# Odd graph eighths through the convolution banks, and new slots for the order of the work

**Trace summary.** One profiled execution on the slowest core, in us unless ns is written; L12 is line 12 of the kernel. 1 busy time (PEld: TensorE's weight loads), 2 busy tenths in 40 slices (PEclk: granted clock), 3 DMA queues, 4 the chain that ended last, 5 costly groups with the idle time before them and its releaser, 6 DMA issues.

```text
span 3968.6 us, 113642 instructions
## 1 busy us (share of the span) xinstructions
PE 3607.0 (91%) x45792; PEld 3333.4 (84%) x45792; DVE 3028.6 (76%) x4877; ACT 2424.3 (61%) x4417; POOL 1325.4 (33%) x1012
## 2 busy tenths in 40 slices
PE   5999999999999999999999998999989999998996
PEld 5888888888888888888888888888888888888885
DVE  3678777787777777787778777777778777777786
ACT  3566665666566656666666665665666666665564
POOL 2343334333333334333333333333333333333320
PEclk9999999999999999999999999999999999999997
DMA  7787788777887778777877787778877787778872
GB/s 238 227 265 241 234 249 258 236 242 225 259 258 223 235 236 269 238 245 240 254 249 247 227 264 250 231 232 249 269 220 248 226 263 251 240 233 262 253 216 99
DMA packets 928608, 952.53 MB, mean 240 GB/s; under 512 B 20294, under 2 KB 657195, under 8 KB 928048
## 3 DMA queue, kind: packets, MB, share of 16 engines
q1 hardware_dynamic: 928048, 944.72, 76.2%
HBM read 511.71 MB, written 432.93 MB: 238 GB/s over the span
## 4 chain that ended last, share of the span: by engine, by line
issue 47%; PE 20%; POOL 17%; DVE 7%; DMA 6%; ACT 1%; SPq 1%; POOLq 0%; ACTq 0%; DVEq 0%
POOL x_low L392 7%; POOL x_sum L405 7%; POOL h_low L410 3%; PE ps_inp L757 3%; PE ps_inp L758 3%; PE ps_inp L759 3%; DMA out<-x 3%; PE ps_tr L808 3%; DMA x<-in_x 2%; DVE x L716 2%; PE ps_tr L793 1%; PE ps_m L757 1%; DVE z L662 1%; DVE pool_in L704 1%; DVE pool_in L696 1%
## 5 line engine op out<-in xcount | busy, mean ns | idle before, releaser
L757 PE MATMUL ps_inp<-x_high,rw_high 128*128 128x384 f32 (+1 forms) x3456 | 1194.2, 346 | 187.8 <-ACT inp L448 84.8
L758 PE MATMUL ps_inp<-x_low,rw_high 128*128 128x384 f32 (+1 forms) x3456 | 1149.9, 333 | 0.0
L759 PE MATMUL ps_inp<-x_high,rw_low 128*128 128x384 f32 (+1 forms) x3456 | 1149.0, 332 | 0.0
L392 POOL TENSOR_TENSOR x_low<-x,x_high 128x768 fp32r<-128x768 f32 (+1 forms) x288 | 619.5, 2151 | 1376.3 <-ACT x_high L439 1376.3
L448 ACT ACTIVATE inp<-ps_inp,derived 128x384 f32<-128x384 f32 (+1 forms) x864 | 489.8, 567 | 663.0 <-PE ps_inp L759 644.6
L757 PEld LDWEIGHTS ps_inp<-x_high,rw_high 128*128 128x128 f32 x3456 | 665.2, 192 | 263.9 <-issue 97.7
L636 DVE TENSOR_SCALAR inp<-ps_inp,derived 128x384 f32<-128x384 f32 (+1 forms) x864 | 504.7, 587 | 443.7 <-PE ps_inp L759 419.2
L493 ACT ACTIVATE h<-ps_h,derived 64x136 f32<-64x136 f32 x1536 | 566.3, 369 | 267.9 <-PE ps_h L759 162.3
L410 POOL TENSOR_TENSOR h_low<-h,h_high 128x272 fp32r<-128x272 f32 x384 | 259.2, 680 | 1239.4 <-DVE h_high L681 1239.4
L758 PEld LDWEIGHTS ps_inp<-x_low,rw_high 128*128 128x128 f32 x3456 | 667.1, 193 | 0.0
L759 PEld LDWEIGHTS ps_inp<-x_high,rw_low 128*128 128x128 f32 x3456 | 665.5, 193 | 0.0
(11 more groups left out here) (61 smaller groups left out, 5631.8 us busy)
## 6 DMA issues: line engine op xcount, KB each, us to landing
inpT<-inp_by_row SPq DMA_DIRECT2D x384, 1024.0 KB, 9.2
inp_by_row<-inp SPq DMA_DIRECT2D x480, 576.0 KB, 6.3
x<-in_x SPq DMA_DIRECT2D x96, 748.0 KB, 8.8
out<-x SPq DMA_DIRECT2D x96, 748.0 KB, 9.8
inp_by_row<-inp SPq DMA_DIRECT2D x96, 384.0 KB, 2.9
x<-in_x SPq DMA_DIRECT2D x48, 680.0 KB, 6.5
out<-x SPq DMA_DIRECT2D x48, 680.0 KB, 7.4
inp_by_row<-yT SPq DMA_DIRECT2D x6, 832.0 KB, 8.4
```

The costliest lines, as they stand in the source:

```text
L392: nc.gpsimd.tensor_tensor(chunk(xl[k % 2], k), by_joint(r, k), chunk(xh[k % 2], k).bitcast(F32), ALU.subtract).then_inc(xl_ready, 1)
L757: nc.tensor.matmul(out, w[0], a[0], start=first, stop=False)
L758: nc.tensor.matmul(out, w[0], a[1], start=False, stop=False)
L759: return nc.tensor.matmul(out, w[1], a[0], start=False, stop=last)
```

**Old kernel.**

| what | us |
|---|---|
| time, median of three runs | 3963.87 (3954.35 to 3965.84) |
| the profiled execution, its own time | 3970.37 |
| its span | 3968.6 |
| TensorE matmul busy (PE) | 3607.0 |
| VectorE busy (DVE) | 3028.6 |
| ScalarE busy (ACT) | 2424.3 |
| GpSimd busy (POOL) | 1325.4 |
| one eviction of a first-stage unit, ScalarE / VectorE (mean) | 0.567 / 0.587 |
| one read of an eighth from DRAM, issue to landing (median) | 9.2 |
| mean TensorE clock granted, share of full speed | 0.973 |

**Computes.**

```python
xm = x.mean(axis=2)
def subset(Ai, c1w, c1b, c2w, c2b, c3w, c3b, rw, rb):
    inp = _conv1x1(rw, rb, x)                        # 256 -> 256 channels
    x1 = jnp.einsum('rc,ncv->nrv', c1w, xm) + c1b[:, None]
    x2 = jnp.einsum('rc,ncv->nrv', c2w, xm) + c2b[:, None]
    m = jnp.tanh(x1[:, :, :, None] - x2[:, :, None, :])
    Af = jnp.einsum('or,nruv->nouv', c3w, m) + c3b[:, None, None]
    Af = Af * alpha[0] + Ai[None, None]              # a 17x17 topology per channel
    return jnp.einsum('ncuv,nctv->nctu', Af, inp)    # the graph product
y = jax.vmap(subset)(A, ...).sum(0)
y = jax.nn.relu(gbn_s[:, None, None] * y + gbn_b[:, None, None] + x)
for k, d in enumerate((1, 2)):
    h = jax.nn.relu(br_s1[k] * _conv1x1(br_w1[k], br_b1[k], y) + br_bb1[k])
    outs.append(br_s2[k] * _tconv(h, br_w2[k], br_b2[k], d) + br_bb2[k])
h = _maxpool_t(jax.nn.relu(mp_s1 * _conv1x1(mp_w1, mp_b1, y) + mp_bb1))
outs.append(mp_s2 * h + mp_bb2)
outs.append(p_s * _conv1x1(p_w, p_b, y) + p_bb)
out = jax.nn.relu(jnp.concatenate(outs, axis=1) + x)
```

**Change tried.** Graph products of the eighths 1, 3, 5 and 7 go into the banks `ps_c` and have semaphores of their own (`odd_full`, `odd_taken`); those of the even eighths stay in `ps_tr`. An odd eighth waits until the convolution ahead of it in the same bank has been added, and a convolution until the odd eighth ahead of it has been evicted. Eighths 2 and 3 are in slot 15, 4 and 5 in slot 21. Nearly all slots are other ones, VectorE evicts 12 units of the first stage in place of 18, and `outB` has a wait more. The temporal convolution is still added to x by VectorE. Left out below are the declarations of the new semaphores, a memset of the two banks during setup, the new argument at the call of `s2`, and blank lines.

```diff
@@ -54,45 +54,46 @@
 UPG = 4
 N_TOP = -(-V // UPG)
 TR_S2 = (N_TOP + 1) // 2
-TRB = TR_S2 + NE
-TOP_AT = (2, 2, 4, 4, 7)
-TOP_OUT = (2, 3, 3, 5, 8)
-S2_AT = (11, 13, 15, 17, 17, 20, 23, 25)
-S2_OUT = (11, 13, 16, 17, 18, 21, 23, 26)
-PROJ_AT = 29
-TANH_AT = 35
-MEAN_AT = 24
+TRB = TR_S2 + NE // 2
+TOP_AT = (0, 2, 2, 5, 9)
+TOP_OUT = (1, 2, 2, 5, 9)
+S2_AT = (11, 12, 15, 15, 21, 21, 24, 27)
+S2_OUT = (12, 12, 16, 16, 21, 22, 27, 27)
+PROJ_AT = 27
+TANH_AT = 28
+MEAN_AT = 26
 YR = 3 * QW + V
-YTR_AT = (28, 31, 33, 37, 38, 39, 43, 46)
-ADD_AT = (28, 32, 34, 37, 39, 43, 43, 47)
-YH_AT = (30, 32, 35, 37, 40, 42, 45, 49)
-YL_AT = (31, 34, 36, 39, 41, 44, 46, 50)
-S3H_AT = (32, 36, 38, 40, 43, 45, 48, 51)
-H_AT = (34, 35, 38, 40, 43, 45, 48, 50)
-S3M_AT = (34, 36, 38, 41, 44, 47, 48, 52)
-M_AT = (34, 37, 38, 40, 44, 47, 48, 52)
-HH_AT = (38, 39, 40, 44, 45, 50, 50, 54)
-PL_AT = (34, 37, 39, 42, 45, 46, 50, 54)
-HL_AT = (37, 37, 39, 45, 45, 46, 50, 54)
-CV0_AT = (41, 52, 56)
-CV1_AT = (43, 52, 57)
-CA0_AT = (44, 52, 56)
-CA1_AT = (44, 54, 57)
-OUTA_AT = (46, 58, 58)
-POOL_AT = (43, 52, 53)
-OUTB_AT = (44, 53, 58)
-STORE_AT = (51, 57, 58)
-LOAD_AT = (20, 24, 25)
-XH_AT = (31, 1, 7, 12, 20, 25)
-XL_AT = (34, 1, 7, 16, 21, 27)
-XSUM_AT = (15, 19, 21, 22, 22, 25, 25)
-READ_AT = (4, 4, 5, 12, 15, 17, 17, 21)
+YTR_AT = (28, 30, 33, 36, 37, 41, 42, 47)
+ADD_AT = (28, 32, 33, 37, 37, 42, 43, 47)
+YH_AT = (30, 35, 35, 38, 40, 45, 45, 49)
+YL_AT = (32, 36, 36, 38, 41, 45, 45, 49)
+S3H_AT = (34, 37, 38, 40, 43, 47, 49, 50)
+H_AT = (34, 37, 38, 41, 44, 47, 49, 51)
+S3M_AT = (34, 37, 38, 42, 44, 47, 49, 51)
+M_AT = (36, 36, 39, 43, 46, 47, 50, 52)
+HH_AT = (34, 38, 39, 43, 45, 48, 51, 57)
+PL_AT = (35, 36, 38, 41, 44, 47, 49, 53)
+HL_AT = (34, 38, 42, 43, 48, 48, 51, 54)
+CV0_AT = (45, 49, 58)
+CV1_AT = (42, 52, 59)
+CA0_AT = (44, 51, 59)
+CA1_AT = (41, 53, 58)
+OUTA_AT = (45, 54, 61)
+POOL_AT = (40, 50, 54)
+OUTB_AT = (43, 51, 60)
+STORE_AT = (46, 54, 61)
+LOAD_AT = (12, 21, 25)
+XH_AT = (32, 0, 6, 14, 19, 25)
+XL_AT = (34, 1, 12, 14, 24, 31)
+XSUM_AT = (14, 17, 23, 24, 24, 25, 27)
+READ_AT = (4, 4, 4, 12, 13, 17, 17, 21)
 def at(slots, q):
@@ -101,7 +102,7 @@
-DVE_UNITS = (0, 2, 9, 12, 13, 15, 16, 19, 21, 22, 23, 24, 25, 26, 30, 33, 34, 35)
+DVE_UNITS = (0, 1, 4, 8, 13, 18, 22, 25, 26, 29, 32, 35)
 ACT_UNITS = [q for q in range(NU) if q not in DVE_UNITS]
 ACC = 16 * V
@@ -260,6 +263,14 @@
             return h * NE + (NE * r + e) // RING, (NE * r + e) % RING
+        def odd_before(q):
+            return sum(s <= q for s in S2_AT[1::2])
+        def convs_before(q, br):
+            return sum(s - NU < q for s in (CV1_AT if br else CV0_AT))
         def by_joint(r, k):
             v0, vs = VCH[k]
             return xb[r][:, :, :].rearrange("c b (t v) -> c b v t", v=V)[:, :, v0:v0 + vs, :]
@@ -317,9 +328,11 @@
                         for cb in range(CB):
                             sp.wait_ge(inp_written[i][cb], n * (16 * NV3 // 2) + 16 * NV3 // 2)
-                used = n * TRB + (TR_S2 + e - RING + 1 if e >= RING else e + NE - RING + 1 - NE)
-                if some(used):
-                    sp.wait_ge(tr_full[1], used)
+                m, old = (n, e - RING) if e >= RING else (n - 1, e - RING + NE)
+                if m >= 0 and old % 2:
+                    sp.wait_ge(odd_full[1], m * (NE // 2) + old // 2 + 1)
+                elif m >= 0:
+                    sp.wait_ge(tr_full[1], m * TRB + TR_S2 + old // 2 + 1)
                 slot = eighth(h, r, e)[1]
                 dst = inpT[:, slot, :, :].rearrange("k (g i) t -> k g (i t)", g=4)
                 src = iscr[r, :, :, :].rearrange("k (g e i) t -> k g e (i t)", g=4, e=NE)[:, :, e]
@@ -459,10 +472,13 @@
                 if e == 0 and some(n * NK):
                     act.wait_ge(y_turned, n * NK)
-                act.wait_ge(tr_full[0], n * TRB + TR_S2 + e + 1)
+                if e % 2:
+                    act.wait_ge(odd_full[0], n * (NE // 2) + e // 2 + 1)
+                else:
+                    act.wait_ge(tr_full[0], n * TRB + TR_S2 + e // 2 + 1)
                 nc.scalar.activation(yT[0:YR, 0, :, 4 * e:4 * e + 4],
-                                     ps_tr[0][0:YR, :].rearrange("k (i t) -> k t i", t=T),
-                                     ACT.Copy).then_inc(tr_taken[0], 1)
+                                     (ps_c if e % 2 else ps_tr)[0][0:YR, :].rearrange("k (i t) -> k t i", t=T),
+                                     ACT.Copy).then_inc((odd_taken if e % 2 else tr_taken)[0], 1)
             def tanh(n):
                 act.wait_ge(tr_taken[1], n * TRB + 1)
@@ -510,6 +526,7 @@
             def outB(m, w, buf):
                 cols = cols_of(WIN[w])
                 act.wait_ge(pool_added, m * NW + w + 1)
+                act.wait_ge(p_added, m * NK + NEED[w])
                 nc.scalar.activation(buf[:, 1, cols], buf[:, 1, cols], ACT.Relu,
                                      bias=der[:, D_B:D_B + 1]).then_inc(outB_done, 1)
@@ -646,15 +664,20 @@
             def take_s2(n, e):
                 if e == 0 and some(n * NK):
                     dve.wait_ge(y_turned, n * NK)
-                dve.wait_ge(tr_full[1], n * TRB + TR_S2 + e + 1)
+                if e % 2:
+                    dve.wait_ge(odd_full[1], n * (NE // 2) + e // 2 + 1)
+                else:
+                    dve.wait_ge(tr_full[1], n * TRB + TR_S2 + e // 2 + 1)
                 nc.vector.tensor_copy(yT[0:YR, 1, :, 4 * e:4 * e + 4],
-                                      ps_tr[1][0:YR, :].rearrange("k (i t) -> k t i", t=T)).then_inc(tr_taken[1], 1)
+                                      (ps_c if e % 2 else ps_tr)[1][0:YR, :].rearrange("k (i t) -> k t i", t=T)
+                                      ).then_inc((odd_taken if e % 2 else tr_taken)[1], 1)
             def turn_y(m, k):
                 if k == 0:
                     for i in range(2):
                         dve.wait_ge(tr_taken[i], m * TRB + TRB)
+                        dve.wait_ge(odd_taken[i], m * (NE // 2) + NE // 2)
                 if some(m * NK + k - 1):
                     dve.wait_ge(y_split, m * NK + k - 1)
@@ -795,22 +818,29 @@
                                                start=True, stop=True)
                 ins.then_inc(tr_full[j % 2], 1)
-            def s2(n, h, r, e):
+            def s2(n, h, r, e, q):
                 count, slot = eighth(h, r, e)
+                banks, full = (ps_c, odd_full) if e % 2 else (ps_tr, tr_full)
                 for cb in range(CB):
-                    pe.wait_ge(tr_taken[cb], n * TRB + TR_S2 + e)
+                    if e % 2 == 0:
+                        pe.wait_ge(tr_taken[cb], n * TRB + TR_S2 + e // 2)
+                        continue
+                    if some(n * (NE // 2) + e // 2):
+                        pe.wait_ge(odd_taken[cb], n * (NE // 2) + e // 2)
+                    if some((n - 1) * NW + convs_before(q, cb)):
+                        pe.wait_ge(conv_added[cb], (n - 1) * NW + convs_before(q, cb))
                 pe.wait_ge(inpT_loaded[slot], count * 16 + 16)
                 pe.sem_inc(graph_begun, 1)
                 for i in range(4):
                     for g in range(4):
                         for cb in range(CB):
-                            ins = nc.tensor.matmul(ps_tr[cb][QW * g:QW * g + V, i * T:(i + 1) * T],
+                            ins = nc.tensor.matmul(banks[cb][QW * g:QW * g + V, i * T:(i + 1) * T],
                                                    top[HB * cb:HB * cb + KC, :, QW * g + 4 * e + i],
                                                    inpT[HB * cb:HB * cb + KC, slot, 4 * g + i, :],
                                                    start=True, stop=True)
                             if i == 3 and g == 3:
-                                ins.then_inc(tr_full[cb], 1)
+                                ins.then_inc(full[cb], 1)
             def s3(m, k, blk):
                 if blk == 0:
@@ -826,12 +856,14 @@
                                 (yh[k % 2][:, kb, :], yl[k % 2][:, kb, :]), kb == 0, kb == CB - 1)
                 ins.then_inc(m_full if blk else h_full, 1)
-            def conv(m, w, br):
+            def conv(m, w, br, odd):
                 t0, ts = WIN[w]
                 n = ts * V // 2
                 pe.wait_ge(hl_ready, m * NK + NEED[w])
                 if some(m * NW + w):
                     pe.wait_ge(conv_added[br], m * NW + w)
+                pe.wait_ge(odd_taken[br], odd)
                 for shift in range(SHIFTS):
                     at = PAD + t0 * V // 2 + (shift - 1) * V * (br + 1)
                     part = br * SHIFTS + shift
@@ -854,10 +886,12 @@
                             s3(m, k, 0)
                         for k in at(S3M_AT, s):
                             s3(m, k, 1)
+                        odd = (m + 1) * (NE // 2) + (odd_before(q) if head else 0)
                         for w in at(CV0_AT, s):
-                            conv(m, w, 0)
```

(8 more changed lines are left out.)

**Outcome.** Run time went down by 4.1%.

The changed kernel takes 3800.07 us (median of 4 runs, 3792.29 to 3804.38) against 3961.48 us, a ratio of 0.9592 with a 95% interval of 0.957 to 0.9615: 161 us or 4.1% faster. The profiled execution has a span of 3802.6 us, against 3968.6 before.

What follows compares the result with a forecast made beforehand. The prediction took TensorE to bound the kernel and summed 3964 - 58 (pair's wait) - 19 (switches) - 33 (transfers) + 25 (ScalarE's queue) + 10 (shared banks) = about 3889 us, range 3830 to 3970.

Steps and rivals of the forecast that it cites:

- TensorE bounds the kernel: Whole kernel: TensorE is busy 91% of the span, and only shortening its idle time, about 361 us, or its switches pays.
- the wait of the pair for VectorE's eviction: Slot 17's pair: the second eighth's wait for the same banks goes with odd eighths in the convolution banks, about 58 us.
- Fewer switches between kinds of product: Entering and leaving graph groups on TensorE: eight groups become six, at 0.2 us each way over 48 samples, saving 19 us.
- Half of the 66 us of waits for rows from DRAM: Graph products' waits for transfers: most eighths get more slots between release and use, so 33 us is gained.
- The forecast feared for eighth 3: Eighth 3, read after slot 11 and used in slot 15: about 10 us for a transfer of 9.2 us.
- ScalarE, with six evictions more, would hold TensorE 25 us longer: First stage: six evictions a sample move to ScalarE, lengthening its in-order queue; TensorE's 84.8 us wait may grow by 25 us.
- convolutions and odd eighths would wait 10 us for each other: Shared convolution banks: convolutions and odd eighths now wait for each other's evictions, costing 10 us or so.

**Why the prediction was wrong.**

The main cause of the measured outcome: TensorE's idle time fell by 160 us, from 361.6 to 201.7 us, because the new order of the work takes away nearly all of three waits that the old one had about once a sample (for VectorE's eviction of a graph bank, 59.6 us; for rows from DRAM, 66.1 to 2.8 us; for ScalarE's eviction of a first-stage unit, 84.8 to 2.7 us) and two thirds of a fourth (for VectorE's eviction of such a unit, 46.4 to 16.3 us). Three parts of the change are each necessary for it. With the graph products put back into one pair of banks the kernel took 4025.4 us in place of 3800; with the output, store and load of x of the second window put back beside the third, 3983.6 us; with VectorE's old list of evictions, 4268.8 us. Neither of the two parts that were tried alone was sufficient: the banks alone took 4008.4 us, of which 48 us are stalls of unknown cause, and the store and load moved up alone 4043.2 us, both slower than the 3958.6 us of the kernel before beside them. So no share of the 161 us can be given to one part. The other slots were never moved one by one, and what each of them is worth isn't shown.

Point by point, against the forecast of 3889 us:

- That TensorE bounds the kernel and that the change pays only through its idle time and its switches: right. Its busy time moved by 6 us of 166.
- That the wait of the pair for VectorE's eviction goes, 58 us: right, 59.6 us went. With the banks back in one pair under the new slots, the graph products waited 230 us for evictions.
- Fewer switches between kinds of product, 19 us for eight graph groups that become six: miscounted. The pair of slot 17 was one group already, so seven became six, and the groups of topologies went from three to four (slots 2, 4, 7 against 0, 2, 5, 9). The busy time didn't show the 19 us: it fell by 6.1 us, which the clock explains and more (below).
- Half of the 66 us of waits for rows from DRAM: mis-sized. 2.8 us were left, so 63 us came and not 33. The forecast feared for eighth 3, with about 10 us for a transfer of 9.2; one wait of 1.4 us stood there. 61.7 us of the old wait stood ahead of the last eighth, which had four slots between its read and its use and now has six. In the medians TensorE was ready for it 9.1 us after the issue of its read, which took 10.3 us; in the changed kernel it is 11.5 us, and the read takes 8.4 us.
- That ScalarE, with six evictions more, would hold TensorE 25 us longer: this is the step that failed, in its sign. The wait fell from 84.8 to 2.7 us. It was no queue of evictions: ScalarE stood 71.5 us, 42 times, ahead of its first split of x until the load had landed, and an eviction stood behind it. Two runs show it from both sides. With the second window's store and load moved up in the kernel before, and all evictions left as they were, TensorE's wait for ScalarE fell from 84.8 to 1.3 us. With them put back together in the changed kernel, ScalarE waited 151.7 us for x, TensorE 97.5 us for ScalarE, and 184 us were lost. The row of ScalarE's wait was in the profile before; I took the engine named last in the wait for its cause, and didn't look at what that engine itself had waited for.
- That convolutions and odd eighths would wait 10 us for each other: right for this order only (1.5 us for the addition, under 1 us for evictions). With the banks alone it was 132 us, and with the old list of evictions 129.8 us one way and 88.0 the other. The term was a property of the slots, and I had guessed it without following them.
- VectorE's waits at first-stage units, 46.4 to 16.3 us, were no term of the sum.
- The clock was no term either. In the kernel before, a gap of 2.28 us was followed by some 3.4 us at half clock, 1.7 us of work. Over the whole span, 183.6 us of TensorE's busy time stood at half clock before and 116.6 us after, by the clock's record in the two traces. That gives back half of the difference, 33.5 us. Busy time fell by only 6.1 us, so the same matmuls took 27 us more at full clock, 10 us of it in topologies and projections; the rest wasn't followed.

The sum of the errors: 30 us for the transfers, 107 us for ScalarE (25 forecast as lost, 82 gained), 30 us for VectorE and 10 us for the shared banks, less some 75 us of small new waits and the 13 of 19 us that busy time didn't give, is 89 us, as the forecast missed: 3889 - 3800 = 89 us. The 75 us are themselves what is left between the four waits and the idle time, so the sum had to close nearly.

**What to carry to other kernels.**

When a wait names an engine, follow it back until it ends at work or at a transfer: here "TensorE waits for ScalarE" was a load of x that had been issued behind two stores. In a pipeline of in-order engines the order is one design: a second pair of banks, an earlier store and load or a shifted eviction each lost time when put alone or taken out, by 50 to 469 us, and mostly because the wait moved to a neighbour. The queue of transfers is such an in-order list as well: a store put ahead of a read held the read until the output was ready, and SyncE's wait there grew from 18.4 to 267.9 us. And a gap on TensorE of some 2 us is to be priced with the slow matmuls behind it: the one of 2.28 us followed here cost 4.0 us.

**What the runs showed of the hardware.**

- A short VectorE instruction between two SBUF tiles can take as long as what GpSimd is at. The cast of 128x272 had a median of 0.295 us in the kernel after and its longest took 0.560 us. With VectorE's old list of 18 evictions in that kernel the longest took 2.160 us, and the mean was 0.533 us against 0.309 us: 47 of the 384 casts took over 1 us, and each of them began while a GpSimd instruction ran and ended 0.16 us behind it. The kernel before had 12 such casts. The Trainium skill (SBUF — State Buffer, Who interferes with whom) says that casts in a two-port mode contend with GpSimd for a shared pair of ports, and that the later one blocks fully; these 47 casts agree.
- TensorE stalled 25 times, 37.8 us in all, inside runs of graph products where the program has no wait. 14 of these stalls stand behind the same product, the 57th of the 64 of eighth 3 in every third sample, and 7 behind the 31st of eighth 3 in the sample before it. It stalled 13 times more, 33.3 us, ahead of the first unit of every third sample, as the program's loop goes; the kernel before had these too (13 times, 21.4 us). With the banks alone changed, a stall of 3.0 to 4.1 us stood 14 times ahead of the same first-stage unit of every third sample. So they hang on the place in the program. What TensorE waited for isn't in the profile, and it wasn't tried.
